# Row scales of the turned panels applied by ScalarE, and another last panel

## What was changed

Four multiply-adds of VectorE per panel (turned panel in PSUM times row scale, plus x) become four multiplications by ScalarE, in place in PSUM, and one addition by VectorE; the last panel keeps the old form. ScalarE's part stands after the hi copies of the block SCALED_LAG = 3 later than the panel's last, VectorE's mixing and statistics one block later than before. Row 7, with four blocks left in the last step, goes to the end of the order. The planner's estimates follow.

```diff
--- before.py
+++ after.py
@@ -28,7 +28,8 @@
 SPLIT_FROM = 3
 RESIDENT = 5
 TURN_LAG = 2
-STATS_LAG = 4
+SCALED_LAG = 3
+STATS_LAG = 5
 NORM_LAG = 9
 LOAD_US = 2.49
 X_US = 0.62
@@ -41,6 +42,7 @@
 SUM_US = 2.35
 MARGIN_US = .1
 FIRST_FINAL = (5, 6)
+LAST_FINAL = 7
 DEFERRED = ("scale", "ready", "parts")
 FINAL_CHAIN = {0: "scale", 1: "ready", 2: "parts"}
 SCALES_AT = 4
@@ -119,7 +121,7 @@
         if t >= 0:
             below = [Item(r, [Block(r, t)]) for r in range(row, np_)]
         if row == np_:
-            again.sort(key=lambda x: (x.r not in FIRST_FINAL, x.r < np_ - RESIDENT, x.r))
+            again.sort(key=lambda x: (x.r not in FIRST_FINAL, x.r == LAST_FINAL, x.r < np_ - RESIDENT, x.r))
         self.held, self.below, self.again = held, below, again
         self.items = held + below + again
         self.order = self.arrange()
@@ -365,8 +367,8 @@
                 if end + TURN_LAG == q:
                     pe += 0.45
                 if end + STATS_LAG == q:
-                    dve += 2.25
-                if end + NORM_LAG == q:
+                    dve += 1.9
+                if q in (end + SCALED_LAG, end + NORM_LAG):
                     act += 1.65
         self.estimate["end"] = pe + 9
         last = {}
@@ -528,6 +530,7 @@
         scales_ready = sem("scales_ready")
         staged = sem("staged")
         transposed = sem("transposed")
+        turned_scaled = sem("turned_scaled")
         mixed = sem("mixed")
         stats_done = sem("stats_done")
         norm_ready = sem("norm_ready")
@@ -832,13 +835,18 @@
             def panel_stats(e):
                 b, r = e % 2, final_items[e].r
                 z = own_x(e)
-                dve.wait_ge(transposed, e + 1)
                 dve.wait_ge(xe_loaded[e], 16)
-                for k in range(K):
-                    cols = slice(k * D + 1, (k + 1) * D)
-                    ins = nc.vector.scalar_tensor_tensor(z[:, cols], turned(e)[:, cols],
-                                                         nbr[:, r * K + k:r * K + k + 1], z[:, cols],
-                                                         ALU.mult, ALU.add)
+                if e < LAST:
+                    dve.wait_ge(turned_scaled, e + 1)
+                    v, u = by_k(z), by_k(turned(e))
+                    ins = nc.vector.tensor_tensor(v[:, :, 1:], v[:, :, 1:], u[:, :, 1:], ALU.add)
+                else:
+                    dve.wait_ge(transposed, e + 1)
+                    for k in range(K):
+                        cols = slice(k * D + 1, (k + 1) * D)
+                        ins = nc.vector.scalar_tensor_tensor(z[:, cols], turned(e)[:, cols],
+                                                             nbr[:, r * K + k:r * K + k + 1], z[:, cols],
+                                                             ALU.mult, ALU.add)
                 ins.then_inc(mixed, 1)
                 dve.wait_ge(mixed, e + 1)
                 for k in range(K):
@@ -1004,6 +1012,17 @@
                 act.wait_ge(multiplied, 2 * x.blocks[-1].m + 2)
                 nc.scalar.activation(panel(x.r), bank(x), ACT.Copy).then_inc(staged, 1)
 
+            def scale_turned(e):
+
+                r = final_items[e].r
+                act.wait_ge(transposed, e + 1)
+                act.wait_ge(scales_ready, 1)
+                for k in range(K):
+                    cols = slice(k * D, (k + 1) * D)
+                    ins = nc.scalar.activation(turned(e)[:, cols], turned(e)[:, cols], ACT.Copy,
+                                               scale=nbr[:, r * K + k:r * K + k + 1])
+                ins.then_inc(turned_scaled, 1)
+
             def normalise(e):
                 z = own_x(e)
                 act.wait_ge(norm_ready, e + 1)
@@ -1032,11 +1051,15 @@
                 for f, end in ends.items():
                     if end + 1 == q and final_items[f].resident is not None:
                         stage(final_items[f])
+                    if end + SCALED_LAG == q and f < LAST:
+                        scale_turned(f)
                     if end + NORM_LAG == q and f < LAST:
                         normalise(f)
             for f, end in ends.items():
                 if end + 1 >= len(final_blocks) and final_items[f].resident is not None:
                     stage(final_items[f])
+                if end + SCALED_LAG >= len(final_blocks) and f < LAST:
+                    scale_turned(f)
                 if end + NORM_LAG >= len(final_blocks) and f < LAST:
                     normalise(f)
 
```

## The program it belongs to

```python
def reference(x, adj, lam):               # x (8192, 128), adj (8192, 8192), float32
    lmax = 1 + relu(lam)
    alpha, beta = (2 * lmax - 2) / lmax, 2 / lmax
    Ak = alpha * eye + beta * adj
    d = Ak.sum(axis=1) ** -0.5            # 0 where infinite
    z = x + (d[:, None] * Ak * d[None, :]) @ x
    return (z - mean(z)) / sqrt(var(z) + 1e-5)     # over the 128 columns
```

## Where the time went without the edit

| | value |
|---|---|
| median of 3 runs | 936.52 us |
| profiled execution: time, span | 936.84 us, 935.0 us |
| TensorE (PE) busy | 819.5 us, 88% |
| VectorE (DVE) busy | 633.4 us, 68% |
| ScalarE (ACT) busy | 501.6 us, 54% |
| GpSimd (POOL) busy | 109.9 us, 12% |
| DMA | 399 GB/s mean over the span, 418 to 423 GB/s in most slices of it |

### Profiler output for the unedited kernel

The page is one execution under the profiler, slowest core; times in us unless marked ns, Lnnn a source line. Parts: engine busy times, 40 slices in busy tenths (PEclk is TensorE's granted clock), DMA queues, the critical chain, the costliest instruction groups (busy, mean ns, idle before and its releaser), DMA issues.

```text
span 935.0 us, 8776 instructions
## 1 busy us (share of the span) xinstructions
PE 819.5 (88%) x2756; PEld 506.8 (54%) x2756; DVE 633.4 (68%) x930; ACT 501.6 (54%) x618; POOL 109.9 (12%) x119
## 2 busy tenths in 40 slices
PE   0077797798798898999999999999999999999995
PEld 0033242243354464555656657576867777777774
DVE  0421521521644566574979899997979999999997
ACT  6353043033063280626363737378888777689872
POOL 2000000000000000000000000001010131335533
PEclk9999999999999999999999999999999999999998
DMA  8999999999999999999999999999999999998961
GB/s 361 421 421 421 422 420 422 420 420 421 422 418 421 422 420 421 420 421 421 422 420 420 408 422 411 423 381 422 418 421 420 421 418 418 405 396 306 373 243 45
DMA packets 56492, 372.82 MB, mean 399 GB/s; under 512 B 6400, under 2 KB 6400, under 8 KB 12544
## 3 DMA queue, kind: packets, MB, share of 16 engines
q1 hardware_dynamic: 56448, 372.27, 97.0%
HBM read 368.05 MB, written 4.19 MB: 398 GB/s over the span
## 4 chain that ended last, share of the span: by engine, by line
PE 49%; DMA 29%; DVE 15%; issue 3%; ACT 2%; SPq 1%; POOL 1%; POOLq 0%; DVEq 0%; ACTq 0%
DMA slot<-adj_dram 25%; PE prod L658 14%; DVE slot_r L757 9%; PE resident L658 8%; PE prod L671 6%; PE prod L673 6%; PE prod L675 6%; DMA slot<-flat_dram 4%; PE resident L671 3%; PE resident L673 3%; PE resident L675 3%; DVE acc L765 1%; DVE slot L839 1%; SPq L614 1%; DVE part L845 1%
## 5 line engine op out<-in xcount | busy, mean ns | idle before, releaser
L974 ACT ACTIVATE hi<-slot 128x1024 fp32r<-128x1024 f32 x218 | 221.9, 1050 | 165.2 <-DMA slot<-adj_dram 128.1
L757 DVE TENSOR_TENSOR slot_r<-slot,hi 128x1024 fp32r<-128x1024 f32 x218 | 260.1, 1226 | 59.0 <-ACT hi L974 58.4
L658 PE MATMUL prod<-slot,y 128*128 128x512 f32 x568 | 257.9, 600 | 28.3 <-DMA slot<-adj_dram 24.7
L983 ACT ACTIVATE slot<-slot 128x2048 f32<-128x2048 f32 (+3 forms) x122 | 172.2, 1413 | 154.1 <-DMA slot<-flat_dram 154.0
L658 PEld LDWEIGHTS prod<-slot,y 128*128 128x128 f32 x568 | 106.9, 191 | 158.0 <-issue 151.0
L765 DVE TENSOR_TENSOR acc<-acc,prod 128x512 f32<-128x512 f32 x151 | 101.5, 680 | 98.1 <-PE prod L658 94.2
L658 PE MATMUL resident<-slot,y 128*128 128x512 f32 x320 | 145.8, 596 | 21.0 <-DMA slot<-adj_dram 21.0
L673 PE MATMUL prod<-slot_r,y_hi 128*128 128x512 f32 x340 | 135.0, 397 | 0.0
L671 PE MATMUL prod<-hi,y_hi 128*128 128x512 f32 x288 | 124.9, 434 | 1.6 <-DVE slot_r L757 0.9
L675 PE MATMUL prod<-hi,y_lo 128*128 128x512 f32 x288 | 112.8, 392 | 0.0
L658 PEld LDWEIGHTS resident<-slot,y 128*128 128x128 f32 x320 | 58.7, 190 | 92.7 <-issue 91.2
(11 more groups left out here) (94 smaller groups left out, 756.5 us busy)
## 6 DMA issues: line engine op xcount, KB each, us to landing
slot<-adj_dram SPq DMA_DIRECT2D x256, 1024.0 KB, 15.1
slot<-flat_dram SPq DMA_DIRECT2D x87, 1024.0 KB, 13.7
y<-x_dram SPq DMA_DIRECT2D x16, 256.0 KB, 7.4
slot<-x_dram SPq DMA_DIRECT2D x16, 256.0 KB, 11.0
out_dram<-slot SPq DMA_DIRECT2D x16, 256.0 KB, 9.1
lam_sb<-lam_dram SPq DMA_DIRECT2D x1, 0.5 KB, 2.8
```

The costliest lines, as they stand in the source:

```text
L658: mm = pe.matmul(bank(x), y[:, p, k * D:(k + 1) * D], slots[b.slot][:, k * W:(k + 1) * W], start=(begins and done == 1), stop=(last and do ...
L757: nc.vector.tensor_tensor(slots_r[b.slot][:, cols], slots[b.slot][:, cols], hi_part(n, F32), ALU.subtract).then_inc(lo_ready, 1)
L974: nc.scalar.activation(hi_part(n), slots[b.slot][:, h * HALF:(h + 1) * HALF], ACT.Copy).then_inc(hi_ready, 1)
L983: ins = nc.scalar.activation(part_of, part_of, ACT.Copy, accum_out=flat_sum[:, b.r % 2, k, j:j + 1])
```

## A guess before measuring

In the last step no engine has much room (VectorE 19.86, TensorE 19.12, ScalarE 16.60 of 20 us). 936.5 + 10.8 of stalls - 2.4 of tail = 944.9, said as 944.5 us, 8 in 10 between 932.5 and 953.

## Measured

Run time went up by 1.3%.

The changed kernel takes 948.88 us (median of 4 runs, 948.74 to 949.25) where the kernel before takes 936.67 us (median of 4 as well): 12.2 us more, ratio 1.0131 with a 95% interval of 1.0118 to 1.0143. The forecast was 944.5 us. Of all runs one, with only the order of rows changed, was slow (1234.01 us at a granted clock of 0.669), and no comparison rests on it.

The account below looks back on a forecast made before the run.

Parts of the forecast that it names:

- TensorE would stall because ScalarE has to wait for the turn: Last step, after each turn: next lo half 3.8 us away, TensorE has 2.8 us of work, stall 1.0 us per panel.
- The scaling would cost ScalarE 1.65 us per panel: Last step, ScalarE: four multiplies per panel take 1.65 us if they cost what its normalisation costs.
- 0.9 us per panel on 12 panels, 10.8 us in all: Last step: stalls over some 12 panels, a few plain halves filling gaps, add 10.8 us to the kernel.
- VectorE's saving of 0.46 us per panel would be void: Last step, 15 panels: one add for four multiply-adds saves VectorE 0.46 us each, void as it idles about 2 us.
- The tail would gain 2.4 us: Kernel's end: last turn but one comes two blocks earlier, last gather can follow the last product, about 2.4 us less.
- The rival: Last step: ScalarE's 3.4 us of room in 20 and plain halves cover its wait; kernel takes 933 us; chance of faster 0.25.

## Afterwards

### Why the prediction was right in its direction and 4 us short

**The main cause.** The kernel became 12.2 us slower (936.67 to 948.88) because ScalarE's scaling stands one block too early in its list. After the hi copies of the block three later than a panel's last, ScalarE must wait for TensorE to finish the block two later and to turn the panel, so it can't prepare further blocks. The hi copy, four lo subtractions, mixing with statistics, one more lo subtraction, one block of matmuls, turn and scaling then follow each other in a loop of 13.41 us per four-block panel, where before VectorE's 11.94 us of work set a pace of 12.01. With the same scaling issued one block later and all else the same, the kernel took 933.81 us: 15.1 us less, and 2.9 us less than the kernel before.

**TensorE would stall because ScalarE has to wait for the turn: right.** From 760 us on ScalarE waits 36.5 us for turns, 14 times, VectorE's waits for hi copies rise from 2.4 to 20.3 us and TensorE's for lo halves from 4.9 to 14.2 us. With the wait kept and the multiplications taken out, the kernel still took 942.86 us. The Trainium skill, in "PSUM — Partial Sum Buffer", section "Engine vs sequencer instructions", calls ScalarE's queue strict FIFO; the trace agrees, as the hi copies start at 801.61 us, behind a scaling that had waited 4.73 us.

**The scaling would cost ScalarE 1.65 us per panel, as its normalisation does: too high.** Four of these multiplications take 1.12 us, 1.02 us until the next copy starts. The normalisation reads and writes SBUF and takes 0.48 us for one, the scaling stays in PSUM and takes 0.34 us. The forecast put the next lo half 3.8 us behind the turn's end and TensorE's work at 2.8 us, a stall of 1.0 us. In the trace it is 3.54 us (800.55 to 804.09 us), as 0.63 us less of scaling is in part made up by hand-overs between engines, and the stall is 0.75 us.

**0.9 us per panel on 12 panels, 10.8 us in all: the term that was too small.** With only the order of rows changed the kernel took 934.57 us, so the measured loss without the tail's gain is 14.3 us (948.88 - 934.57). It builds up from the first turn to the fifteenth, over 14 intervals and not 12, at 1.0 us each on average (1.3 us in the second and the third, of four blocks each): both factors were too low. The forecast took the stall behind the scaling as the rule, the one behind the statistics as an exception ("up to 1.8 where VectorE's statistics fall behind it too"), and then took something off for plain halves. In the trace both stalls come in the same panel, 0.75 and 0.61 us. Nor is the sum of TensorE's stalls the loss, since VectorE had set the pace and TensorE already stood idle for 0.68 us of a panel (11.33 of 12.01 us busy). The loss is the loop's period over VectorE's pace, 13.41 - 12.01 = 1.40 us. Plain halves could fill little: the last step has 3 in 100. The surer way would have been to add up the loop from turn to turn.

**VectorE's saving of 0.46 us per panel would be void: right, and more widely than was said.** It is real (0.68 us for 1.11), but in the changed kernel VectorE stands idle for 1.8 to 2.4 us of a four-block panel. Even with the scaling one block later, where it does no harm, the kernel gained only 0.8 us (933.81 for 934.57 with the order of rows alone): TensorE was busy for 52.98 of 53 us from 860 us on, and in between both kernels wait for ScalarE to copy finished rows out of PSUM. The Trainium skill, in "Perfetto Trace Analysis", section "Optimizing Scalar/DVE Operations", says that if VectorE is saturated, moving work to ScalarE may make sense. Here the trace shows VectorE saturated before (11.94 of 12.01 us), and the move gained 0.8 us at the better place and cost 14.3 us where it was put.

**The tail would gain 2.4 us: right.** With the order of rows changed alone the kernel took 934.57 us, 2.2 us less than before; the last gather starts at 923.76 us instead of 925.84 and follows the last product.

**The rival, that ScalarE's idle time and plain halves cover its wait and the kernel takes 933 us:** it missed for this kernel. ScalarE's idle time before (41.4 us of waits in the last step) lay where it was already ahead, waiting for free buffers, constants or rows to stage. Now 36.5 us of it stand at the turns, with the next hi copies behind them. With the scaling one block later the rival's condition nearly holds (TensorE's waits for lo halves are 4.4 us, where the kernel before had 4.9), and 933.81 us were measured.

So the forecast of +8.0 us on 936.5 (+10.8 of stalls, -2.4 of tail, rounded down) stands against +12.2 on 936.67 (+14.3 and -2.2): the range of 932.5 to 953 us held it, and the first term was short by 3.5 us. That both of its factors were near is in part luck, as it was summed from one stall and a guess at the rest, not from the loop that sets the period.

### What to carry to other kernels

When work moves to an engine with idle time, ask what that work must wait for, and what stands behind it in that engine's list: an engine that feeds the bottleneck needs its lead more than its idle time. Add up the loop that the new wait closes, from one occurrence to the next, and compare it with the present period; if it is longer, issue the work later in the list, where what it waits for is already done (here one block made 15.1 us). And where two engines are both nearly full, taking work from one is worth little more than the other's idle time: here TensorE had 0.7 us of 53 left in the late stretch, and the kernel gained 0.8 us in all.

### What was not expected of the hardware

A 128x128 float32 ScalarE instruction with a scale per partition took 0.34 us from PSUM to PSUM and 0.48 us, with a bias as well, from SBUF to SBUF; four in a row took 1.12 and 1.65 us. The Trainium skill, in "Perfetto Trace Analysis", section "Optimizing Scalar/DVE Operations", gives ScalarE a smaller access overhead on PSUM than on SBUF; the order of the two agrees with the trace, which doesn't tell the bias from the memory. VectorE's 128x508 addition with one operand in PSUM took 0.68 us where four multiply-adds of 127 columns took 1.11 us.
